# The first quad of heads in two spans of keys, with a running maximum

### What does this kernel compute?

```python
q, k, v = jnp.split(x_mod @ qkv_w, 3, axis=-1)       # 16 heads of 16
q, k = _rope(_rms(q, lnq_w), _rms(k, lnk_w), pos)
scores = jnp.einsum('bhqd,bhkd->bhqk', q, k) / jnp.sqrt(jnp.float32(Dh))
attn = jax.nn.softmax(scores, axis=-1)
attn_out = jnp.einsum('bhqk,bhkd->bhqd', attn, v)
x = x + gate_msa[:, None, :] * (attn_out @ proj_w + proj_b)
```

### What was edited?

Quad 0 is computed in two spans, blocks 0 to 3 (the first 512 keys) and blocks 4 to 7. The first span uses the maxima over the first 512 keys, which are the first 8 of the early maxima; the second uses the maxima over all keys. GpSimd works out the shift of the first span, and the factor exp(new shift - old shift) that the first span's sums and denominators are multiplied by before both spans are added (`attn_out` of spans 0 and 1). The shift rows of the first span are copied by ScalarE, those of the second by VectorE. Eleven maxima, not ten, come before the last unit's stack; the maxima that stood ahead of block 0 stand now inside the blocks. The last unit's stack is copied in three steps by ScalarE and one by VectorE (before: two and two), and banks, order of copies and the places of outputs and shifts are changed with it.

```diff
...
@@ -70,20 +70,23 @@
 NO = {g: i for i, g in enumerate(NORMS)}
 
 MAXIMA = QD * OT * HALVES
-EARLY = 10
-CARRY = 5
-BLOCK_MAXIMA = (1, 1, 2, 3, 3, 2) + (2,) * 8 + (3, 2) * 3
-SHIFT_LAG = (1, 3, 3)
+LOWER = QD * OT
+EARLY = 11
+BLOCK_MAXIMA = (8, 0, 1, 2, 3, 3, 2, 7) + (2,) * 6 + (3, 3) + (2,) * 8
+SHIFT_LAG = (1, 2, 2)
 BLOCKS = NT
+SPAN_AT = (0, BLOCKS // 2) + tuple(BLOCKS * n for n in range(1, NQ + 1))
+SPANS = len(SPAN_AT) - 1
+ROWS_AT = 3
+OUT_AT = (7, 12, 20, 28)
+LAST_SHIFT_AT = 21
 WARM_S5 = (25, 5)
 WARM_FIRST = 3
 WARM_KEYS = (7, 3, 8, 8)
 WARM_TAIL = (2, 3, 2, 10, 4)
-WARM_ROWS = 9
 PV_LAG = 2
 PAIR = 2
 PROBS = 4
-OUT_AT = 4
 PART_AT = 22
 PROJ_AT = (24, 29)
 WG_AT = (22, 24)
...
@@ -371,9 +381,9 @@
 
             return P67[:, BANK + j * D:BANK + (j + 1) * D] if u == UNITS - 1 else unit_tile(u, j)[:, D:]
 
-        def stack_banks(a):
-
-            return ((T_BANK, FF_OUT), (BU_BANK, S5_OUT))[a]
+        def stack_bank(a, e):
+
+            return ((P67[:, 0:BANK], FF_OUT), (P67[:, BANK:], S5_OUT))[a][e]
 
         def query_bank(a):
 
@@ -390,12 +400,18 @@
 
             eng.wait_ge(STACKED[u], 16 * OT)
 
+        def first_heads_stacked(eng):
+
+            stacked(eng, UNITS - 2)
+            eng.wait_ge(stk_act, 2 * OT + 1)
+            eng.wait_ge(stk_dve, 1)
+
         def all_stacked(eng):
 
             for u in STACKED:
                 stacked(eng, u)
-            eng.wait_ge(stk_act, 3 * OT)
-            eng.wait_ge(stk_dve, OT)
+            eng.wait_ge(stk_act, 2 * OT + 3)
+            eng.wait_ge(stk_dve, 1)
 
         def high_slots(u):
             return slice(0, 3) if is_q(u) else slice(1, 6, 2)
@@ -419,10 +435,10 @@
                       if x not in MAX_ORDER]
         LAST_MAX = [max(i for i, x in enumerate(MAX_ORDER) if x[0] == m) for m in range(NQ)]
 
+        def span_of(b):
+            return max(g for g in range(SPANS) if SPAN_AT[g] <= b)
+
         def plan_stream():
-
-
-
 
             blocks, done = [[]], 0
 
@@ -436,26 +452,22 @@
                     done += 1
 
             add(EARLY)
-            blocks.append([])
-            add(LAST_MAX[0] + 1 + CARRY - EARLY)
-            for n in range(NQ):
-                for t in range(BLOCKS):
-                    b = BLOCKS * n + t
-                    blocks.append([])
-                    add(BLOCK_MAXIMA[b] if b < len(BLOCK_MAXIMA) else 0)
-                    if n > 0 and t == OUT_AT:
-                        blocks[-1].append(("out", n - 1))
-                    if b == PART_AT:
-                        blocks[-1].append(("shift", NQ - 1))
-                    if b == PART_AT:
-                        blocks[-1].append(("part", 0))
+            for b in range(BLOCKS * NQ):
+                blocks.append([("rows", 0)] if b == ROWS_AT else [])
+                add(BLOCK_MAXIMA[b] if b < len(BLOCK_MAXIMA) else 0)
+                if b in OUT_AT:
+                    blocks[-1].append(("out", OUT_AT.index(b)))
+                if b == LAST_SHIFT_AT:
+                    blocks[-1].append(("shift", NQ - 1))
+                if b == PART_AT:
+                    blocks[-1].append(("part", 0))
             planned, last, pos, turn = [], {}, 0, 0
             last_max = max(i for i, e in enumerate(e for entries in blocks for e in entries) if e[0] == "max")
             for i, entries in enumerate(blocks):
                 planned.append([])
                 for kind, arg in entries:
-                    bank = (2, 3, 1)[turn % 3] if i == 0 else (6, 7, 4, 5)[turn % 4] if i == 1 else (6, 7, 5)[turn % 3] if pos <= last_max else 6
-                    turn += 1
+                    bank = (2, 3, 1)[pos % 3] if i == 0 else (6, 7, 5)[turn % 3] if pos <= last_max else 6
+                    turn += i > 0
                     planned[-1].append((pos, kind, arg, bank, last.get(bank, -1)))
                     last[bank] = pos
                     pos += 1
@@ -463,12 +475,7 @@
 
         STREAM = plan_stream()
         STREAM_AT = {(kind, arg): pos for block in STREAM for pos, kind, arg, _, _ in block}
-        STREAM_FIRST = len(STREAM[0]) + len(STREAM[1])
...
             rotate(4)
 
+            def low_shift():
+
+                w = QD * OT
+                pool.wait_ge(bank_used, LOWER)
+                st = Steps(pool, low_steps)
+                by_tile = lambda ap: ap.rearrange("p (h t) -> p h t", h=QD)
+                st(g.tensor_scalar(by_tile(negm[:, 1, :]), pmax[:, 0, :, :, 0], -1.0, None, M))
+                st.wait()
+                st(g.tensor_copy(low_shifts[:, 0:w], negm[:, 1, :]))
+                st.wait()
+                st(g.tensor_tensor(out=low_shifts[:, w:2 * w], in0=negm[:, 1, :], in1=low_shifts[:, 0:w], op=SU))
+
+            def low_weights():
+
+                w = QD * OT
+                pool.wait_ge(mstep, FIRST_SHIFT_STEPS)
+                pool.wait_ge(low_steps, LOW_STEPS)
+                g.tensor_tensor(out=low_diff, in0=shifts[:, :], in1=low_shifts, op=SU).then_inc(low_diffs, 1)
+                pool.wait_ge(low_diffs, 1)
+                g.tensor_tensor(out=low_args, in0=low_diff[:, 0:w], in1=low_diff[:, w:2 * w], op=AD).then_inc(low_args_in, 1)
+
+            low_shift()
             pool.wait_ge(low_last, 1)
             pool.wait_ge(ld_blk, 16 * 2)
             gated(w_proj[:, :, :], 2, KD)
@@ -771,15 +800,15 @@
             all_stacked(pool)
             g.memset(w_g2[0:REST, MC - 1, :], 0.0).then_inc(pads_set, 1)
             pool.wait_ge(pads_set, 1)
-            pool.wait_ge(ld_mlp, 16 * 5)
-            gated(w_g2, 3, MC)
+            low_weights()
 
             def shift_split(m):
 
                 w = QD * OT
                 pool.wait_ge(shift_max, m)
                 if m == 1:
-                    pool.wait_ge(rows_T, 1)
+                    pool.wait_ge(bank_ready, STREAM_AT["rows", 0] + 1)
+                    pool.wait_ge(low_args_in, 1)
                 else:
                     pool.wait_ge(bank_ready, STREAM_AT["shift", m - 1] + 1)
                 st = Steps(pool, pool_mstep, SHIFT_STEPS * (m - 1))
@@ -787,7 +816,10 @@
                 st.wait()
                 st(g.tensor_tensor(out=shifts[:, w:2 * w], in0=negm[:, 0, :], in1=shifts[:, 0:w], op=SU))
 
-            for m in range(1, NQ):
+            shift_split(1)
+            pool.wait_ge(ld_mlp, 16 * 5)
+            gated(w_g2, 3, MC)
+            for m in range(2, NQ):
                 shift_split(m)
 
 
@@ -1205,11 +1237,10 @@
                 dve.wait_ge(mid_last, 1)
                 v.tensor_tensor(out=sl[:, :, low_slot(u), :], in0=rest, in1=mid, op=SU).then_inc(low_last, 1)
 
-            def stack_in(a):
-                dve.wait_ge(stkT_dve, a + 1)
-                bank = stack_banks(a)[1]
-                v.tensor_copy(stack_of(UNITS - 1, a, slice(0, ST_ROWS), 8, NH),
-                              bank[0:ST_ROWS, :].bitcast(BF16).rearrange("p (h q) -> p h q", h=8)).then_inc(stk_dve, 1)
+            def stack_in():
+                dve.wait_ge(stkT_dve, 1)
+                v.tensor_copy(stack_of(UNITS - 1, 1, slice(0, ST_ROWS), 0, 8),
+                              stack_bank(1, 0)[0:ST_ROWS, :].bitcast(BF16).rearrange("p (h q) -> p h q", h=8)).then_inc(stk_dve, 1)
 
 
             ff_residual(0)
@@ -1278,6 +1309,10 @@
                 st.wait()
                 st(v.tensor_tensor(out=shifts[:, w:2 * w], in0=negm[:, 0, :], in1=shifts[:, 0:w], op=SU))
 
+            def rows_copy(bank, pos, m):
+                rows = slice(SP_ROWS, ST_ROWS)
+                v.tensor_copy(q_st[rows, QD * m:QD * (m + 1), :].rearrange("s h q -> s (h q)"), bank.bitcast(BF16)[rows, :]).then_inc(bank_used, 1)
+
             def shift_copy(bank, pos, m):
                 reach(dve, shift_dma, 16 * SHIFTS * (m - 1))
                 v.tensor_copy(shiftT[:, :], bank[0:SHIFTS * QD * OT, 0:P // 2].bitcast(BF16)).then_inc(bank_used, 1)
@@ -1293,11 +1328,22 @@
                 dve.wait_ge(wg_parted, 2 * i + 1)
                 v.tensor_tensor(out=wg_lo[i], in0=w, in1=wg_hi[i].bitcast(F32), op=SU).then_inc(wg_parted, 1)
 
-            def attn_out(bank, pos, n):
+            def attn_out(bank, pos, g):
 
                 pt = bank[:, 0:OWN].rearrange("p (t h d) -> p t h d", t=OT, h=QD)
-                if n > 0:
-                    dve.wait_ge(bank_used, STREAM_AT["out", n - 1] + 1)
+                summed = slice(0, DH + 1)
+                if g == 0:
+                    dve.wait_ge(low_w_in, 1)
+                    v.tensor_tensor(out=low_out[:, :, :, summed], in0=pt[:, :, :, summed],
+                                    in1=low_w.rearrange("p (h t) -> p t h", h=QD).unsqueeze(3).to_broadcast([P, OT, QD, DH + 1]),
+                                    op=M).then_inc(bank_used, 1)
+                    return
+                dve.wait_ge(bank_used, STREAM_AT["out", g - 1] + 1)
+                n = g - 1
+                if n == 0:
```

(170 more changed lines are left out.)

### Where does the old version spend its time?

How to read it: one execution, slowest core, us unless ns; L and a number is a source line. 1 busy time by engine, 2 the same in 40 slices (tenths; PEclk the granted TensorE clock), 3 DMA queues, 4 the chain that set the end, 5 groups by cost and what they waited for, 6 DMA issues and landing times.

```text
span 205.9 us, 3778 instructions; the slowest of 8 cores (205.0 to 205.9 us)
## 1 busy us (share of the span) xinstructions
PE 191.4 (93%) x1378; PEld 135.4 (66%) x1378; DVE 154.6 (75%) x368; ACT 117.3 (57%) x196; POOL 73.8 (36%) x112
## 2 busy tenths in 40 slices
PE   8997889799999999999997997979999999999994
PEld 2456678578999699699683744435455455544993
DVE  4989998856888568979897899999998959117121
ACT  6055964348618748734985676246585678863120
POOL 5128101568997757416825645006000000001000
DMA  4999995000000000064028046780000000000001
GB/s 84 279 310 301 319 296 188 23 0 0 2 5 0 0 3 0 0 120 87 0 47 158 5 86 118 166 255 3 1 3 0 0 3 1 3 0 2 3 0 51
DMA packets 19586, 15.04 MB, mean 73 GB/s; under 512 B 13488, under 2 KB 17008, under 8 KB 19568
## 3 DMA queue, kind: packets, MB, share of 16 engines
q1 hardware_dynamic: 19568, 14.80, 27.0%
HBM read 11.38 MB, written 0.26 MB: 57 GB/s over the span
## 4 chain that ended last, share of the span: by engine, by line
PE 47%; DVE 29%; issue 9%; POOL 6%; ACT 6%; DMA 1%; POOLq 0%; SPq 0%; DVEq 0%; ACTq 0%
DVE pmax L1258 7%; PE P L2029 6%; PE P L1721 5%; PE P L2016 5%; PE P L1974 4%; PE P L1803 3%; PE P L1816 3%; PE P L1788 3%; PE P L1775 3%; PE P L2159 2%; POOL nrm L606 2%; PE P L1711 2%; PE P L1833 2%; DVE s_buf L1171 2%; DVE bn L842 1%
## 5 line engine op out<-in xcount | busy, mean ns | idle before, releaser
L1258 DVE TENSOR_REDUCE pmax<-P 128x1 f32<-128x512 f32 x64 | 40.3, 681 | 3.4 <-PE P L1974 3.2
L1676 ACT ACTIVATE s_buf<-P 128x1024 f32<-128x1024 f32 x32 | 31.0, 1021 | 13.7 <-PE P L2016 13.7
L1721 PE MATMUL P<-zeros_bf 128*128 128x512 bf16 x97 | 27.3, 415 | 1.3 <-DVE zeros_bf L939 1.0
L1974 PE MATMUL P<-work,q_st 96*128 96x512 bf16 x64 | 20.5, 382 | 2.9 <-DVE pmax L1258 1.2
L1816 PE MATMUL P<-w_hi,h_hi 128*128 128x256 f32 x64 | 19.2, 299 | 0.0
L1487 ACT ACTIVATE s_buf<-P,small 128x256 f32<-128x256 f32 x32 | 13.4, 469 | 9.5 <-PE P L1788 5.2
L1721 PEld LDWEIGHTS P<-zeros_bf 128*128 128x128 bf16 x97 | 9.9, 106 | 13.1 <-issue 4.3
L1816 PE MATMUL P<-w_hi,h_lo 128*128 128x256 f32 x64 | 18.1, 283 | 0.0
L1816 PE MATMUL P<-w_lo,h_hi 128*128 128x256 f32 x64 | 18.1, 283 | 0.0
L2029 PE MATMUL P<-s_buf,v_all 128*32 128x256 f32 x256 | 17.1, 385 | 0.2 <-ACT s_buf L1676 0.2
L1495 ACT ACTIVATE h_hi<-s_buf 128x512 fp32r<-128x512 f32 x16 | 9.8, 628 | 12.5 <-PE P L1816 12.3
(11 more groups left out here) (257 smaller groups left out, 427.5 us busy)
## 6 DMA issues: line engine op xcount, KB each, us to landing
v_all<-in_L_cond_W SPq DMA_DIRECT2D x2, 1024.0 KB, 18.0
work<-in_L_cond_adaln_w SPq DMA_DIRECT2D x1, 1536.0 KB, 23.7
s_buf<-in_L_cond_w_w SPq DMA_DIRECT2D x2, 640.0 KB, 8.3
work<-in_L_cond_Wm SPq DMA_DIRECT2D x1, 768.0 KB, 10.3
w_qkv<-in_L_cond_qkv_w SPq DMA_DIRECT2D x1, 768.0 KB, 13.3
s_buf<-in_L_cond_w_w SPq DMA_DIRECT2D x1, 704.0 KB, 5.0
x_tok<-in_x SPq DMA_DIRECT2D x2, 256.0 KB, 5.1
work<-in_L_cond_Wm SPq DMA_DIRECT2D x1, 512.0 KB, 5.4
```

The lines of the kernel that those rows point to most:

```text
L1258: v.tensor_reduce(out=pmax[:, m, hd, t, half:half + 1], in_=bank, axis=AX.X, op=ALU.max).then_inc(bank_used, 1)
L1676: a.activation(probs[:, b % PROBS, :], (P01, P23)[b % 2][:, :], ACT.Exp).then_inc(p_ready, 1)
L1721: mm(bank, zeros_bf[:, :], zeros_bf[:, :].unsqueeze(1).to_broadcast([P, BANK // P, P]), start=True, stop=True)
L1974: return mm(bank, q_st[0:SP_ROWS, h, t * P:(t + 1) * P], k_st[0:SP_ROWS, h, half * BANK:(half + 1) * BANK], start=True, stop=True)
```

### How fast was the old version?

| | before |
|---|---|
| time, median of 3 runs | 207.46 us |
| the profiled execution's own time | 207.67 us |
| its span, slowest core | 205.9 us |
| TensorE matmuls busy | 191.4 us (93%) |
| VectorE busy | 154.6 us (75%) |
| ScalarE busy | 117.3 us (57%) |
| GpSimd busy | 73.8 us (36%) |
| largest line in the chain that ended last | VectorE `pmax`, 7% of the span |

### Did it help?

Run time went up by 2.3%.

The changed kernel takes 212.34 us (median), against 207.54 us for the kernel before on the same chip: a ratio of 1.0227 (95% interval 1.0207 to 1.0247). One execution of each kernel took some 21 us longer (in the changed kernel with the cores of one die at a granted clock of 0.80 to 0.84), and the ratio leaves both out.

What follows compares the result with a forecast made beforehand. VectorE's maxima were taken to bound the stretch up to quad 1, TensorE that from quad 1 to quad 3. The terms, 0.8 + 1.3 - 0.4, were called nearly 2 us, giving 205.5 us, range 203.0 to 207.8.

Steps and rivals of the forecast that it cites:

- a sooner start of quad 1: Quad 1 still waits for its maximum, which fewer late maxima and stack copies precede; gain about 0.5 to 1 us.
- an earlier last shift: Ahead of quad 3: the shift's DMA lies behind a pair of blocks, against 2.75 us before; gain about 1.3 us.
- one output transpose more: Between quad 1 and quad 3: TensorE does one output transpose more, 0.44 us by the chain's like ones.
- VectorE, and not the wait for the first block, sets this stretch: Behind the last unit's stack copy: VectorE's back-to-back maxima, about 0.61 us each, bound it, busy 5.07 of 5.30 us.
- From quad 1 to quad 3 TensorE is the limit and its work is the same.: Quad 1 to quad 3: TensorE is full, 8.40 of 8.40 us, its work unchanged but for one output transpose, 0.44 us.
- the saved stack copy: Ahead of quad 1's maximum: VectorE makes one stack copy less, a gain of 0.6 us.
- the missing late maximum: Ahead of quad 1's maximum: 21 late maxima stand, not 22, a gain of 0.6 us.
- The strongest way to the other side: Stack copies and reused banks delay the last stack, 9 maxima hold quad 1's first block back 2 us; about 208.5 us.

### Why was the prediction wrong?

The forecast was 205.5 us, with 203.0 to 207.8 as its range; 212.34 us was measured. It was added up from a sooner start of quad 1 (0.8 us), an earlier last shift (1.3 us) and one output transpose more (0.4 us lost). These terms give 1.7 us, that is 205.8 us rather than 205.5; the difference decides nothing.

**The step that failed is that TensorE's work behind the start of quad 1 stays the same and takes the same time. The main cause is TensorE's granted clock, for which the prediction had no term.** On the slowest core the change makes two stretches of 3.4 us at half clock (0.50, that is 1.2 GHz), from 148 and from 172 us. The kernel before has none there. With products with zeros put only where TensorE was waiting, and nothing else changed, the clock stayed at 0.998 to 1.000 on every core and the time fell from 212.34 to 209.78 us. So 2.56 of the 4.8 us are the clock. The rest of the 4.8 us parts as follows: with the last blocks of the table taking as many maxima each as before and the last shift in its old place as well, 208.91 us (0.87 us for their placing); what remains over the kernel before, 1.4 us, is the cost of the two spans together with the rest of the new table.

The Trainium skill, page "TensorE: Matmul & The Clock Gate", section "A second HAM failure mode: psum-queue depth-cycling", tells of a kernel with bf16 matmuls of 512 columns that cycle through PSUM banks, in which TensorE's short idle times between groups of matmuls come often enough for the clock to swing between half and full. The trace agrees: from 144.0 to 148.1 us, ahead of the first fall, TensorE was busy 2.60 of 4.10 us, in pieces between VectorE's maxima (in the kernel before 3.76 of 4.10 us, and no fall), and from 168 to 171 us, ahead of the second, 1.59 of 3.00 us. The same page, under "Terms", puts the penalty at the throttled time multiplied by the share of pulses withheld. By it two stretches of 3.4 us at half clock would cost an estimated 3.4 us; the runs gave 2.56 us.

Point by point:

- *Quad 1 begins 0.5 to 1 us sooner, because its maximum does.* The size came out by luck. On core 0 the first block of quad 1 started 0.63 us sooner (148.38 against 149.01 us; 0.43 us in the mean of the eight cores), while quad 0 itself started 6.85 us sooner. That VectorE, and not the wait for the first block, sets this stretch was right. But quad 1's maximum came 0.36 us later on that core (144.28 against 143.92 us; 0.52 us in the mean), and before the change the block did not wait for it: TensorE had quad 0's blocks to run and went on to quad 1 without a wait, 5.1 us after the maximum. After the change it was 4.1 us, ended by the wait for the shift's DMA.
- *"From quad 1 to quad 3 TensorE is the limit and its work is the same."* This step failed, by the clock first of all: on the slowest core this work ran at half clock for 6.8 us. Apart from that, the new table has issued 39 maxima when quad 1 starts (11 early, 26 in blocks 0 to 7, 2 ahead of block 8), the old one 41 (23 + 16 + 2). Two more are left for the stretch behind it, and VectorE gets there the addition of the two spans (0.29 us) and new idle times: 0.69 us behind quad 1's first scores, 0.40 us at 159 us. From the start of quad 1 to the end of the last maximum it took 17.5 us before and 19.8 us after, and the last maximum ended at 168.16 instead of 166.55 us. With the last blocks' maxima and the shift put back, the end came at 167.58 us, still 1.0 us late on a core at full clock. That delay belongs to the two spans or to the two maxima more that their table leaves for this stretch (its last two stand in block 19, the last of the kernel before in block 18); a table that has issued 41 when quad 1 starts was not run, so the shares of the two are not shown.
- *Where the saved stack copy went.* The forecast counted VectorE's missing copy of a part of the last keys' stack (0.6 us) and the missing late maximum (0.6 us) as gains. VectorE had taken its 39th maximum at 148.75 us before and at 148.99 us after, so both were lost again. The timeline of core 0 shows where: 0.90 us of idle time at 126 us, behind the first span's shift rows and TensorE's fillers; 0.61 us at 130.7 us, for ScalarE's second stack copy; 0.40 us and a copy of 0.70 instead of 0.43 us for the second span's shift rows. The kernel before had one such idle time, 0.77 us, ahead of 129.16 us.
- *The last shift, one pair earlier, gains 1.3 us.* This failed, and in sign. The 2.75 us between the old shift's transpose and quad 3's first block were not a wait. A whole pair of blocks ran inside them, and in front of quad 3 TensorE's weight loads stood idle for only 0.54 us. The new place cost more than that: the shift stands ahead of block 20, behind the last maximum and an output that use the same bank, and that pair started 4.80 us after the one before it, not 2.54. The kernel before with the new end of the table and the shift's new place took 208.83 us, 1.2 us more than without them. On core 0 the pair that begins with block 20 came 0.87 us later after the one before it, with 1.22 instead of 0.27 us from the output's transpose to the scores; the three pairs behind it gained 0.43 us, and the maxima's new places ahead of it cost the remaining 0.76 us.
- *The strongest way to the other side* was said to be a later first block of quad 1, 2 us, and 208.5 us. It named the right place, the maxima bunched ahead of quad 1 (6.84 us from one pair to the next on core 0, before 2.85), but the wrong price. The block was not late; what the bunch cost was TensorE's idle time in front of it, and through that the clock.

What is not settled: why some cores hold their clock through the same waits. With the end of the table put back and no fillers, three cores kept it, three ran at half clock for 3.4 us and two for 6.8 us, all with identical instructions.

### What carries over to other kernels?

Starting a stage earlier gives TensorE the same work over a longer time, and where another engine sets the pace, TensorE then idles in new places. The products with zeros that went with the old waits (97 before, 80 after) are missing there. Put some into the new waits, but only inside them, since fillers behind the last wait cost 0.66 us between two pairs of blocks (5.46 instead of 4.80 us). When work is moved between blocks, count what is still outstanding at each milestone (here 39 against 41 maxima), not only when the milestone comes. Before booking the time between a transfer's start and its user as a gain, read from the engine's own idle time how much of it was a wait, and check which bank an entry reuses before it is put ahead of a block.

### What did the runs show of the hardware?

The loss of clock differed between cores with identical instructions, and came in two sizes, 3.4 and 6.8 us at half clock. With the end of the table put back, the spans of one execution were 206.7 to 207.1 us without, 207.7 to 208.3 us with 3.4 us and 209.2 to 209.3 us with 6.8 us of it, so each 3.4 us cost some 1.1 to 1.3 us of span. In four executions of the changed kernel itself they were 207.2 us (clock 0.999), 208.6 to 209.7 us (0.992) and 210.0 to 210.6 us (0.984), so there the first 3.4 us cost 1.4 us or more. A wait alone did not bring the clock down: in the kernel before with the new end of the maxima, the pair that begins with block 20 started 0.87 us later after the one before it, and all clocks stayed at 0.998 to 1.000.
